# Two attentions of a decoder taken in two passes over the batches, with steps of two heads by two batches

## The chip, the cores and the metric

The kernel runs on one core of one Trainium2 chip. The metric is the device time of one execution in microseconds (us). The engines are named as the profile names them: PE is TensorE (matmuls; its weight loads are PEld), DVE is VectorE, ACT is ScalarE, POOL is GpSimd and SP is SyncE, which here only issues loads.

## The reference

A decoder of two layers over x of 4 batches by 256 tokens by 256 features (fp32), each sublayer followed by a residual add and a layer norm. The two parts that are changed are the causal self-attentions, 16 heads of 128:

```
# layer 0
q, k, v = query @ w_q + b_q, query @ w_k + b_k, query @ w_v + b_v     # 256 -> 16 heads x 128
logits = einsum('bthd,bThd->bhtT', q, k) * rsqrt(128) - 1e10 * (not causal)
out = einsum('bhtT,bThd->bthd', softmax(logits), v).reshape(B, T, 2048) @ w_o + b_o
# layer 1: 4 key/value heads, each for 4 query heads; no biases
q, k = apply_rotary(q, cos, sin), apply_rotary(k, cos, sin)
out = (softmax(causal(q k^T / sqrt(128))) v * head_scale).reshape(...) @ Wo
```

Between them stand a graph attention that keeps, in each row of a similarity matrix (1024 x 256), the entries not below the 76th largest (its search runs beside layer 0's attention), and 32 masked experts; after layer 1's attention come a second cross attention and 16 + 4 experts.

## The kernel before

Every fp32 product is made of three: an operand is split into a high part that TensorE multiplies in one pass and a low part, and `mm3` (lines 109 to 111) issues high x high, low x high and high x low. So every weight is loaded raw (L373), split by POOL into high (L388) and low (L391), and used by PE.

Both attentions run the function `attention`. Its **step** is one head of all four batches; four heads make a **group**, of which there are four, and a group's weights are loaded, split and used once. A **unit** is one PSUM bank of 512 columns: a projection to one head's queries or keys for two batches (6 products), half a head's output of probabilities by values, called pv (two batches), or one bank of output (24 products 256 wide for two token tiles). In layer 0 a step has four projection units (k, k, q, q); in layer 1 only the first head of a group has keys, so one step has four and three have two. Units take turns in a ring of three PSUM banks, 5 to 7, numbered through the program (`first`, `number`, `ring_bank`); `claim` on PE waits until the unit three numbers before has been taken (semaphore `s_taken`). Units that don't exist at the edges are counted by `skip`. Banks 0 to 2 hold a step's scores, 3 and 4 the transposed probabilities.

On PE a step is: `scores` of the next head (L662 to L671: causal mask, products by 128 and 256 columns), projections of the head after that, `transposes` of this head's probabilities (L686) in three banks, and `pv` (L705, L706). In layer 0 three of the four units stand ahead of the first two transposed banks and the fourth ahead of the last. In layer 1 the projection of a group's first head comes after pv (`late`). A group ends with the next group's values (8 tiles of 6 products, layer 0 alone; layer 1 makes all values before its loop) and `output`: 8 tiles x 4 heads x 3 = 96 products 256 wide.

The other engines, in the order of their queues:
- DVE: `peaks` (L929) of the next scores; takes the projection units (layer 0 adds biases, L915 and L917; layer 1 multiplies by cosines and sines, L906 and L908, into the tile `sim`); `inverse` (L936); the low half of pv (`a_ot_lo`, L947); values (L922); the output's add to x (L953). In layer 0 its gaps are filled with the search for the threshold: `threshold` (L962 to L978), 20 operations for each of eight tiles of rows, alternately the 8 largest (MAX8) and their removal (MATCH_REPLACE8). Each head carries 5 of them; another 20 stand between the values and output units of a group. One tile is searched ahead of the loop: 4 operations with the projections, 16 with the eight value tiles. `keep` applies threshold and sigmoid to the similarities, `symmetric` adds their transposes (L1001).
- ACT: `exps` (L808), the copies of transposed probabilities `pt` (L814), the high half of pv (`a_ot_hi`, L823 and L825), and `norm` (L836), which multiplies probabilities by the inverse sums. Ahead of the loop it copies the value tiles (L872). In layer 1 it copies each group's value columns out of `all_vals` (L876).
- POOL: `split_proj` for each head, `split_v` and `split_o` for each group, and in layer 1 the rotation's add (L545) of every projection unit.
- SP: waits for the splits that free the raw tiles and loads the next group's v, q, k and then o.

The last group's output is made apart (`last_output`), over PSUM banks 0 to 3, which are opened by a product with zeros (L732): heads 0 and 1 during the last step's pt, head 2 and, in layer 0, the transposes of the kept similarities (L748), then head 3.

Three of the four groups run in a hardware loop on each engine (`Fori`), the fourth is written out behind it, so semaphore values and some addresses are computed in registers.

## Time and profile before

| | us |
|---|---|
| median of 3 runs | 976.03 |
| lowest and highest | 974.88, 978.35 |
| the profiled execution, by the device's time | 976.53 |
| its span, first to last instruction | 974.6 |
| PE, PEld busy in the span | 905.7, 755.1 |
| DVE, ACT, POOL busy in the span | 651.1, 417.5, 388.1 |
| TensorE's mean granted clock, share of full speed | 0.965 |

The profile is of one execution. The busy time of an engine is what its instructions took; it is idle while it waits for a semaphore. A row of the timeline has its start, its duration, the engine, the line, what it writes and reads, the shapes, and in brackets how long the engine was idle before it and which instruction ended the wait. Matmuls overlap, so the distance of two starts is what a matmul costs, not the duration.

### The profile page before, as it was taken

To read this page: it belongs to the slowest core of one execution; us is meant where nothing else is said; L and a number is where in the kernel's file an instruction comes from. 1 tells how busy PE (TensorE), PEld (TensorE's weight loads), DVE (VectorE), ACT (ScalarE), POOL (GpSimd) and SP (SyncE) were. 2 spreads that over 40 slices of the span, in tenths; PEclk is the share of its full clock that TensorE was granted. 3 is DMA by queue.
4 is the path that set the end of the run, shared out by engine and by line. 5 is a ranking of instruction groups with operands and counts; after the bars stand their busy time and mean duration, and the time that the engine had idled before them with its cause. 6 is when DMAs were issued, how large, how long until landed. Compare 5 with 4: busy or idle time off the path is not lost. (4 is left out here: it accounts for less than half of the span.)

```text
span 974.6 us, 16748 instructions
## 1 busy us (share of the span) xinstructions
PE 905.7 (93%) x5146; PEld 755.1 (77%) x5146; DVE 651.1 (67%) x1444; ACT 417.5 (43%) x1185; POOL 388.1 (40%) x367
## 2 busy tenths in 40 slices
PE   6899999999999779999969999999998689999995
PEld 4688888898898657777747888787887468888885
DVE  3466676776767779888875766668473755555555
ACT  4166336436428121111025865657574533233232
POOL 2976142041010242223333452434430238777773
PEclk9899999999999879999979999999999879999998
DMA  6012011000000331220000000000000001111111
GB/s 185 23 44 87 1 43 43 0 22 0 0 1 1 91 126 47 69 71 29 1 0 28 2 23 27 22 27 0 22 1 13 22 12 48 48 48 48 48 38 44
DMA packets 38420, 34.21 MB, mean 35 GB/s; under 512 B 4384, under 2 KB 34032, under 8 KB 38384
## 3 DMA queue, kind: packets, MB, share of 16 engines
q1 hardware_dynamic: 38384, 33.76, 11.4%
q8 instruction: 19, 0.31, 0.1%
q14 instruction: 17, 0.14, 0.0%
HBM read 32.70 MB, written 1.05 MB: 35 GB/s over the span
## 5 line engine op out<-in xcount | busy, mean ns | idle before, releaser
L808 ACT ACTIVATE a_probs<-bank,a_neg_peak 128x128 f32<-128x128 f32 (+1 forms) x256 | 103.1, 425 | 104.5 <-DVE a_neg_peak L929 104.5
L1415 DVE SCALAR_TENSOR_TENSOR b_acc<-bank,b_gate,b_acc 128x256 f32<-128x256 f32 x256 | 111.5, 479 | 14.0 <-PE bank L1326 7.6
L1325 PE MATMUL bank<-b_w,xt_hi 128*128 128x512 f32 x256 | 103.9, 406 | 0.1
L1326 PE MATMUL bank<-b_w,xt_lo 128*128 128x512 f32 x256 | 102.5, 400 | 0.0
L836 ACT ACTIVATE a_probs<-a_probs,a_row_inv 128x128 f32<-128x128 f32 (+1 forms) x256 | 91.8, 447 | 4.0 <-DVE a_row_inv L936 4.0
L929 DVE TENSOR_REDUCE a_neg_peak<-bank 128x2 f32<-128x512 f32 (+1 forms) x96 | 65.1, 689 | 29.4 <-PE bank L671 15.2
L545 POOL TENSOR_TENSOR a_queries<-sim 128x512 f32<-128x512 f32 x32 | 40.9, 1279 | 104.4 <-DVE sim L908 103.6
L814 ACT ACTIVATE a_probs_t<-bank 128x512 f32<-128x512 f32 x96 | 54.0, 597 | 57.0 <-PE bank L686 56.7
L705 PE MATMUL bank<-a_probs_t,a_vals 128*128 128x256 f32 x256 | 76.4, 380 | 0.0
L1735 DVE TENSOR_TENSOR d_h<-d_silu,bank 128x512 f32<-128x512 f32 x40 | 27.5, 688 | 73.0 <-PE bank L111 72.8
L109 PE MATMUL bank<-a_wo_hi,a_ot_hi 128*128 128x256 f32 x256 | 73.6, 287 | 0.0
L1530 POOL TENSOR_TENSOR d_h_lo<-d_h,d_h_hi 128x512 fp32r<-128x512 f32 x40 | 51.8, 1296 | 53.4 <-ACT d_h_hi L1649 39.9
L110 PE MATMUL bank<-a_wo_lo,a_ot_hi 128*128 128x256 f32 x256 | 71.9, 281 | 0.0
L111 PE MATMUL bank<-a_wo_hi,a_ot_lo 128*128 128x256 f32 x256 | 71.9, 281 | 0.0
L670 PE MATMUL bank<-a_keys,a_queries 128*128 128x256 f32 x256 | 71.3, 400 | 0.0
L1283 POOL TENSOR_TENSOR b_masked<-b_raw,tern 128x1024 bf16<-128x1024 f32 x16 | 34.3, 2149 | 80.6 <-PE bank L1314 80.6
L1742 DVE SCALAR_TENSOR_TENSOR x<-bank,d_gate,x 128x256 f32<-128x256 f32 x160 | 64.5, 477 | 2.6 <-PE bank L111 0.2
L109 PE MATMUL bank<-xt_hi,d_w_hi 128*128 128x512 f32 x160 | 63.9, 400 | 0.0
L110 PE MATMUL bank<-xt_lo,d_w_hi 128*128 128x512 f32 x160 | 63.9, 399 | 0.0
L111 PE MATMUL bank<-xt_hi,d_w_lo 128*128 128x512 f32 x160 | 63.8, 399 | 0.0
L1356 ACT ACTIVATE b_w<-bank 128x1024 fp32r<-128x1024 bf16 x16 | 16.4, 1026 | 100.4 <-PE bank L1314 100.3
L1325 PEld LDWEIGHTS bank<-b_w,xt_hi 128*128 128x128 f32 x256 | 49.0, 192 | 12.0 <-DVE b_acc L1415 0.4
(271 smaller groups left out, 2464.4 us busy)
## 6 DMA issues: line engine op xcount, KB each, us to landing
b_raw<-_L_ffn_expert_masks_dram SPq DMA_DIRECT2D x32, 256.0 KB, 2.8
d_raw<-in_L_ffn_we_dram SPq DMA_DIRECT2D x48, 128.0 KB, 2.2
a_raw_k<-in_L_attn_w_k_dram SPq DMA_DIRECT2D x4, 512.0 KB, 4.7
a_raw_q<-in_L_attn_w_q_dram SPq DMA_DIRECT2D x4, 512.0 KB, 3.9
a_raw_v<-in_L_attn_w_v_dram SPq DMA_DIRECT2D x4, 512.0 KB, 5.1
a_raw_o<-in_L_attn_w_o_dram SPq DMA_DIRECT2D x4, 512.0 KB, 3.6
a_raw_q<-in_L_attn_Wq_dram SPq DMA_DIRECT2D x4, 512.0 KB, 4.1
a_raw_o<-in_L_attn_Wo_dram SPq DMA_DIRECT2D x4, 512.0 KB, 3.5
```

What stands on the lines that cost most here:

```text
L109: nc.tensor.matmul(out, l_hi, r_hi, start=start, stop=False)
L110: nc.tensor.matmul(out, l_hi, r_lo, start=False, stop=False)
L111: return nc.tensor.matmul(out, l_lo, r_hi, start=False, stop=stop)
L670: nc.tensor.matmul(out, queries[:, b * T + P:(b + 1) * T], keys[:, b * T:b * T + width], start=True, stop=False)
L705: nc.tensor.matmul(out, vals[:, 2 * b, s], probs_t[:, at:at + T], start=True, stop=False)
L808: nc.scalar.activation(probs[h % 2][:, i, at:at + width], c.banks[i][:, at:at + width], ACT.Exp, bias=neg_peak[:, n:n + 1], accum_out=row_ ...
L836: last = nc.scalar.activation(part, part, ACT.Copy, scale=row_inv[:, h % 2, n + r:n + r + 1])
L929: nc.vector.tensor_reduce(neg_peak[:, n:n + rows], c.banks[i][:].rearrange("p (r k) -> p r k", r=rows), AX.X, ALU.max, negate=True).then_i ...
L1325: nc.tensor.matmul(out, c.xt_hi[:, k, cols], w[j][:, k], start=k == 0, stop=False)
L1326: last = nc.tensor.matmul(out, c.xt_lo[:, k, cols], w[j][:, k], start=False, stop=k == KC - 1)
L1415: last = nc.vector.scalar_tensor_tensor(acc[e][:, t], c.banks[t % RING][:, e * D:(e + 1) * D], g, acc[e][:, t], ALU.mult, ALU.add)
L1742: last = nc.vector.scalar_tensor_tensor(c.x[:, t], c.banks[4 + u][:, (t % 2) * D:(t % 2 + 1) * D], g, c.x[:, t], ALU.mult, ALU.add, accum_ ...
```

## The change

`attention` is written anew around a step of **two heads by two batches**. The sixteen pairs of head and half are 8 pairs of heads for batches 0 and 1, and then the same 8 for batches 2 and 3: 16 steps as before, `PASS_STEPS` = 8 a pass. A group is still four heads, thus `STEPS` = 2 steps, and there are eight groups: each group's weights are loaded and split in both passes. Values of a group are 4 tiles, not 8, and its output 48 products, not 96. Step and unit numbers are Python numbers; the loops, registers, `skip` and the group copy of values are gone. `ring_units` numbers the ring.

In layer 1, a step of a group's first pair has three units (k, q, q: one key head serves both heads), the other step two; four of the eight value tiles are made at the start (two ahead of step 0's scores and two after), four in step 6. In layer 0 the search is 10 operations a step in steps 0 to 13, five pairs, and the first tile's 16 operations lie over 4 value tiles; `keep` works on all eight tiles in step 14. `last_output` has two banks, not four. SP loads q, k, v, o. POOL's preparation of the keys for the graph attention is spread over four steps.

**POOL, layer 1, around the first split of output weights (`a1_wo`).** `a1_queries` and `a1_keys` are rotations, `sim` their source; `a1_raw_*` are loaded weights. Before:

```order
L544 REGISTER_ALU
L545 TENSOR_TENSOR a1_queries<-sim 128x512
L544 REGISTER_ALU
L545 TENSOR_TENSOR a1_queries<-sim 128x512
L537 ISA
L388 TENSOR_TENSOR a1_wo_hi<-a1_raw_o,one 128x1024
L389 REGISTER_ALU
L391 TENSOR_TENSOR a1_wo_lo<-a1_raw_o,a1_wo_hi 128x1024
L544 REGISTER_ALU
L545 TENSOR_TENSOR a1_queries<-sim 128x512
L544 REGISTER_ALU
L545 TENSOR_TENSOR a1_queries<-sim 128x512
```

and after:

```order
L578 TENSOR_TENSOR a1_keys<-sim 128x512
L578 TENSOR_TENSOR a1_queries<-sim 128x512 x2
L390 TENSOR_TENSOR a1_wo_hi<-a1_raw_o,one 128x1024
L393 TENSOR_TENSOR a1_wo_lo<-a1_raw_o,a1_wo_hi 128x1024
L390 TENSOR_TENSOR a1_wk_hi<-a1_raw_k,one 128x256
L390 TENSOR_TENSOR a1_wq_hi<-a1_raw_q,one 128x2x256
L393 TENSOR_TENSOR a1_wk_lo<-a1_raw_k,a1_wk_hi 128x256
L393 TENSOR_TENSOR a1_wq_lo<-a1_raw_q,a1_wq_hi 128x2x256
L578 TENSOR_TENSOR a1_queries<-sim 128x512 x2
```

The split of the next group's k and q weights now stands between the split of o and the two rotations that follow it, and SP issues the load of these q and k after that of o.

**ACT, layer 0, from the first exps to the loop.** `a_vals` are value tiles, `a_row_inv` the inverse sums. Before:

```order
L808 ACTIVATE a_probs,a_row_sum<-bank,a_neg_peak 128x128 x4
L808 ACTIVATE a_probs,a_row_sum<-bank,a_neg_peak 128x256 x4
L872 ACTIVATE a_vals<-bank 128x512 x8
L836 ACTIVATE a_probs<-a_probs,a_row_inv 128x128 x4
L836 ACTIVATE a_probs<-a_probs,a_row_inv 128x256 x4
```

and after:

```order
L827 ACTIVATE a_probs,a_row_sum<-bank,a_neg_peak 128x128 x4
L827 ACTIVATE a_probs,a_row_sum<-bank,a_neg_peak 128x256 x4
L869 ACTIVATE a_vals<-bank 128x512 x4
L855 ACTIVATE a_probs<-a_probs,a_row_inv 128x128 x4
L855 ACTIVATE a_probs<-a_probs,a_row_inv 128x256 x4
```

Four copies of values stand ahead of the first normalising where eight stood.

**DVE, the end of layer 0's attention.** `a_raw_q` and `a_raw_k` hold the sigmoids there, `thr` the thresholds. Before:

```order
L988 TENSOR_SCALAR a_raw_k<-a_raw_k,quarter 128x1024
L991 SCALAR_TENSOR_TENSOR sim<-sim,thr,a_raw_q 128x256 x4
L991 SCALAR_TENSOR_TENSOR sim<-sim,thr,a_raw_k 128x256 x3
L976 MATCH_REPLACE a_work<-a_top,a_work 128x256
L974 MAX a_top<-a_work 128x8
L976 MATCH_REPLACE a_work<-a_top,a_work 128x256
L974 MAX a_top<-a_work 128x8
L978 COPY thr<-a_top 128x1
L991 SCALAR_TENSOR_TENSOR sim<-sim,thr,a_raw_k 128x256
L947 SCALAR_TENSOR_TENSOR a_ot_lo<-bank,bias_t,a_ot_hi 128x512 x2
L1001 TENSOR_TENSOR sim<-sim,bank 128x512 x4
L953 TENSOR_TENSOR x<-x,bank 128x512 x4
```

and after:

```order
L951 SCALAR_TENSOR_TENSOR a_ot_lo<-bank,bias_t,a_ot_hi 128x512 x2
L987 TENSOR_SCALAR a_raw_q<-a_raw_q,quarter 128x1024
L987 TENSOR_SCALAR a_raw_k<-a_raw_k,quarter 128x1024
L990 SCALAR_TENSOR_TENSOR sim<-sim,thr,a_raw_q 128x256 x4
L990 SCALAR_TENSOR_TENSOR sim<-sim,thr,a_raw_k 128x256 x4
L951 SCALAR_TENSOR_TENSOR a_ot_lo<-bank,bias_t,a_ot_hi 128x512 x2
L999 TENSOR_TENSOR sim<-sim,bank 128x512 x4
L958 TENSOR_TENSOR x<-x,bank 128x512 x2
```

The search has left the last steps, and the last output is two adds.

The core of the diff:

```diff
--- before.py
+++ after.py
...
+PASS_STEPS, STEPS = HEADS // 2, GROUP // 2
+PAIRS_OF_HEADS = 2 * PASS_STEPS
...
-    def units(self, h):
-
-        if self.rope and h % GROUP:
-            return [("q", 0), ("q", 1)]
+    def units(self, s):
+
+        if self.rope:
+            return [("k", 0), ("q", 0), ("q", 1)] if s % 2 == 0 else [("q", 0), ("q", 1)]
         return [("k", 0), ("k", 1), ("q", 0), ("q", 1)]
...
+def ring_units(units, rope):
+
+
+    number = {}
+
+    def add(step, s, count):
+        for u in range(count):
+            number[step, s, u] = len(number)
+
+    def proj(s):
+        if s < PAIRS_OF_HEADS:
+            add("proj", s, len(units(s)))
+
+    proj(0)
+    proj(1)
+    if not rope:
+        add("v", 0, NT // 2)
+    for s in range(PAIRS_OF_HEADS):
+        late = rope and s % STEPS
+        if not late:
+            proj(s + 2)
+        add("pv", s, 2)
+        if late:
+            proj(s + 2)
+        if rope and s == PASS_STEPS - 2:
+            add("v", 1, NT // 2)
+        if s % STEPS and s < PAIRS_OF_HEADS - 1:
+            if not rope:
+                add("v", (s + 1) // STEPS, NT // 2)
+            add("o", s // STEPS, 2)
+    return number
...
-                with sp.Fori(0, GROUPS - 1) as g:
+                for g in range(1, LAST_GROUP + 1):
+                    sp.wait_ge(s_split_proj, g * STEPS)
+                    weights.load(sp, "q", g)
+                    weights.load(sp, "k", g)
                     if not rope:
-                        sp.wait_ge(s_split_v, g + 1)
-                        weights.load(sp, "v", g + 1)
-                    sp.wait_ge(s_split_proj, g * GROUP + GROUP)
-                    weights.load(sp, "q", g + 1)
-                    weights.load(sp, "k", g + 1)
-                    sp.wait_ge(s_split_o, g + 1)
-                    weights.load(sp, "o", g + 1)
+                        sp.wait_ge(s_split_v, g)
+                        weights.load(sp, "v", g)
+                    sp.wait_ge(s_split_o, g)
+                    weights.load(sp, "o", g)
...
+                for s in range(LAST + 1):
+                    if s % STEPS:
+                        split_o(s // STEPS)
+                    if s + 3 <= LAST:
+                        split_proj(s + 3)
+                    if s + 2 <= LAST:
+                        rotate(s + 2)
+                    if s % STEPS == 0 and s < LAST - 1 and not rope:
+                        split_v(s // STEPS + 1)
+                    if not rope and s % STEPS and s // STEPS < 4:
+                        split_keys(s // STEPS)
+                    if not rope and s == 9:
+                        ternary()
...
                 def output(g):
                     pe.wait_ge(s_split_o, g + 1)
-                    for u in range(OU):
-                        if u % (OU // 2) == 0:
-                            pe.wait_ge(s_taken, taken(g, ("pv", GROUP - 1), u // (OU // 2)))
-                        bank = claim(g, "o", u)
+                    pe.wait_ge(s_taken, taken("pv", g * STEPS + 1, 1))
+                    for u in range(2):
+                        bank = claim("o", g, u)
...
+                def last_output(heads):
+
+                    pe.wait_ge(s_split_o, LAST_GROUP + 1)
+                    pe.wait_ge(s_exp, PAIRS_OF_HEADS * NT)
+                    pe.wait_ge(s_taken, taken("pv", LAST - 1 + (heads.stop - 1) // 2, (heads.stop - 1) % 2))
+                    for u in range(2):
...
+                proj(0, range(len(units(0))))
+                if rope:
+                    first_values(range(0, 2))
+                scores(0)
+                proj(1, range(len(units(1))))
+                if rope:
+                    first_values(range(2, 4))
+                    pe.wait_ge(s_vals, NT // 2)
+                else:
+                    values(0)
+                for s in range(LAST + 1):
+                    late = rope and s % STEPS
+                    count = len(units(s + 2)) if s + 2 <= LAST else 0
+                    early = 0 if rope or not count else count - 1
+                    if s < LAST:
+                        scores(s + 1)
+                    else:
+                        last_output(range(0, 2))
+                    if not late:
+                        proj(s + 2, range(0, early))
+                    if early:
+                        transposes(s, range(0, 2))
+                    if not late:
+                        proj(s + 2, range(early, count))
+                    transposes(s, range(2 if early else 0, 3))
+                    pv(s)
+                    if late:
+                        proj(s + 2, range(count))
+                    if rope and s == PASS_STEPS - 2:
+                        values(1)
+                    if s % STEPS and s < LAST:
                         if not rope:
-                            values(g)
-                        output(g)
-                    else:
-                        last_output(g, range(0, 3), range(2, 3))
-                        if not rope:
-                            kept_transposes(g)
-                        last_output(g, range(3, 4), range(0, 3))
-                        last_output(g, range(0, 4), range(3, 4))
-
-                proj(-1, GROUP, range(len(units(GROUP))))
-                if rope:
-                    all_values(range(0, NT // 2))
-                scores(-1, GROUP)
-                proj(-1, GROUP + 1, range(len(units(GROUP + 1))))
-                if rope:
-                    all_values(range(NT // 2, NT))
-                    pe.wait_ge(s_vals, NT)
-                else:
-                    values(-1)
-                with pe.Fori(0, GROUPS - 1) as g:
-                    turn(g, True)
-                turn(GROUPS - 1, False)
+                            values(s // STEPS + 1)
+                        output(s // STEPS)
+                last_output(range(2, 3))
+                if not rope:
+                    kept_transposes()
+                last_output(range(3, 4))
...
+                PART = 2 * ROUNDS // STEPS
...
+                for u in range(len(units(0))):
+                    proj(0, u)
+                peaks(0)
+                for u in range(len(units(1))):
+                    proj(1, u)
                     threshold(NT - 1, u, u + 1)
                 if not rope:
-                    skip(-1, ("pv", GROUP - 1), 2)
-                search, rest = GROUP, 2 * ROUNDS - GROUP
-                if rope:
-                    skip(-1, "o", OU)
-                dve.wait_ge(s_taken, number(-1, "v", 0) + RING)
-                for u in range(VU):
-                    if not rope:
+                    search, rest = len(units(1)), 2 * ROUNDS - len(units(1))
+                    for u in range(NT // 2):
                         dve.wait_ge(s_vals, u + 1)
-                    dve.sem_inc(s_taken, 1)
-                    threshold(NT - 1, search + rest * u // VU, search + rest * (u + 1) // VU)
-                if not rope:
-                    skip(-1, "o", OU)
-                for i in range(3):
-                    inverse(-1, GROUP, i)
+                        dve.sem_inc(s_taken, 1)
+                        threshold(NT - 1, search + rest * u // (NT // 2), search + rest * (u + 1) // (NT // 2))
+                inverses(0)
                 if not rope:
                     dve.wait_ge(s_residual, 1)
-                with dve.Fori(0, GROUPS - 1) as g:
-                    turn(g, True)
-                turn(GROUPS - 1, False)
+                for s in range(LAST + 1):
+                    late = rope and s % STEPS
+                    count = len(units(s + 2)) if s + 2 <= LAST else 0
+                    tile, search = s // STEPS, s % STEPS * PART
+                    if s < LAST:
+                        peaks(s + 1)
+                    if not late:
+                        for u in range(count):
+                            proj(s + 2, u)
+                            if s < 2 * (NT - 1):
+                                threshold(tile, search + 2 * u, search + 2 * u + 2)
+                        if s < 2 * (NT - 1):
+                            threshold(tile, search + 2 * count, search + PART)
+                        if s < LAST:
+                            inverses(s + 1)
+                    pv(s)
+                    if late:
+                        for u in range(count):
+                            proj(s + 2, u)
+                        if s < LAST:
+                            inverses(s + 1)
+                    if not rope and s == LAST - 1:
+                        keep(range(NT))
+                    if rope and s == PASS_STEPS - 2:
+                        for u in range(NT // 2):
+                            values(1, u)
+                    if s % STEPS and s < LAST:
+                        if not rope:
+                            for u in range(NT // 2):
+                                values(s // STEPS + 1, u)
+                        for u in range(2):
+                            output(s // STEPS, u, ring_bank("o", s // STEPS, u))
+                if not rope:
+                    symmetric()
+                for u in range(2):
+                    output(LAST_GROUP, u, c.banks[u])
```

## Rows read from the trace of the kernel before

**Rows 1.** Stages: us, PE, PEld, DVE, ACT, POOL busy (count), PEclk, DMA share, GB/s

```profile
55.88:312.80 256.92, 255.33 (x1505) 219.31 (x1505) 179.92 (x421) 137.01 (x437) 68.00 (x69) 1.00 0.07 23
312.80:332.20 19.40, 18.40 (x144) 17.55 (x144) 14.85 (x30) 6.86 (x15) 0.00 (x0) 1.00 0.01 3
...
505.90:530.86 24.96, 23.52 (x106) 18.24 (x107) 14.77 (x24) 8.87 (x27) 9.04 (x8) 1.00 0.00 1
530.86:734.76 203.90, 194.18 (x1227) 166.76 (x1228) 133.28 (x232) 138.28 (x438) 79.76 (x72) 1.00 0.06 18
734.76:752.00 17.24, 16.22 (x128) 15.36 (x128) 5.74 (x9) 6.87 (x15) 0.00 (x0) 1.00 0.00 1
```

**Rows 2.** PE timeline, layer 0: output, next turn's scores, projection, next head, third turn

```profile
118.41 0.28 PE L109 MATMUL bank<-a_wo_hi,a_ot_hi 128*128 128x256 f32 x1
...
129.93 0.39 PE L662 MATMUL bank<-causal,ident_bf 128*128 128x512 bf16 x1
...
133.14 0.48 PE L109 MATMUL bank<-xt_hi,a_wk_hi 128*128 128x512 f32 x1
...
142.76 0.38 PE L662 MATMUL bank<-causal,ident_bf 128*128 128x512 bf16 x1
...
203.97 0.39 PE L662 MATMUL bank<-causal,ident_bf 128*128 128x512 bf16 x1
```

**Rows 3.** PE timeline, layer 0: first value tile and first scores of the loop

```profile
44.57 0.47 PE L109 MATMUL bank<-a_wv_hi,xt_hi 128*128 128x512 f32 x1 [0.94 <-DVE a_queries L915]
...
55.88 0.39 PE L662 MATMUL bank<-causal,ident_bf 128*128 128x512 bf16 x1
```

**Rows 4.** ACT timeline, layer 0: first value copy, normalising, transposed copy

```profile
46.24 0.60 ACT L872 ACTIVATE a_vals<-bank 128x512 f32<-128x512 f32 x1 [6.28 <-PE bank L111]
...
57.73 2.88 ACT L836 ACTIVATE a_probs<-a_probs,a_row_inv 128x128 f32<-128x128 f32 x8 [1.06 <-DVE a_row_inv L936]
...
64.02 1.09 ACT L814 ACTIVATE a_probs_t<-bank 128x512 f32<-128x512 f32 x2 [0.21 <-PE bank L686]
```

**Rows 5.** DVE timeline, layer 0: two operations of the search, one pair apart

```profile
319.61 0.43 DVE L974 MAX8 a_top<-a_work 128x8 f32<-128x256 f32 x1
...
320.67 0.43 DVE L974 MAX8 a_top<-a_work 128x8 f32<-128x256 f32 x1
```

**Rows 6.** PE timeline, end of layer 0: first zero product, last pv

```profile
312.80 0.38 PE L732 MATMUL bank<-zero,ident_bf 128*128 128x512 bf16 x1 [1.34 <-issue]
...
319.53 0.38 PE L705 MATMUL bank<-a_probs_t,a_vals 128*128 128x256 f32 x1
```

**Rows 7.** DVE timeline, end of layer 0: low halves of last heads

```profile
313.31 1.41 DVE L947 SCALAR_TENSOR_TENSOR a_ot_lo<-bank,bias_t,a_ot_hi 128x512 fp32r<-128x512 f32 x2 [0.41 <-ACT a_ot_hi L825]
...
321.85 0.75 DVE L947 SCALAR_TENSOR_TENSOR a_ot_lo<-bank,bias_t,a_ot_hi 128x512 fp32r<-128x512 f32 x1
```

**Rows 8.** PE timeline, layer 1: three starts of scores, a late projection

```profile
517.62 0.39 PE L662 MATMUL bank<-causal,ident_bf 128*128 128x512 bf16 x1 [0.21 <-POOL a_queries L545]
...
530.86 0.39 PE L662 MATMUL bank<-causal,ident_bf 128*128 128x512 bf16 x1 [0.96 <-ACT a_all_vals L872]
...
567.14 0.39 PE L662 MATMUL bank<-causal,ident_bf 128*128 128x512 bf16 x1 [1.48 <-POOL a_queries L545]
...
574.70 0.48 PE L109 MATMUL bank<-xt_hi,a_wq_hi 128*128 128x512 f32 x1
```

**Rows 9.** POOL timeline, layer 1: two rotations, and the split of output weights

```profile
563.62 1.27 POOL L545 TENSOR_TENSOR a_queries<-sim 128x512 f32<-128x512 f32 x1 [0.85 <-DVE sim L908]
565.74 1.26 POOL L545 TENSOR_TENSOR a_queries<-sim 128x512 f32<-128x512 f32 x1 [0.85 <-DVE sim L908]
566.97 1.89 POOL L388 TENSOR_TENSOR a_wo_hi<-a_raw_o,one 128x1024 fp32r<-128x1024 f32 x1
568.94 2.36 POOL L391 TENSOR_TENSOR a_wo_lo<-a_raw_o,a_wo_hi 128x1024 fp32r<-128x1024 f32 x1
```

**Rows 10.** POOL timeline, layer 0: first split after loads of q, k

```profile
68.46 0.61 POOL L388 TENSOR_TENSOR a_wk_hi<-a_raw_k,one 128x256 fp32r<-128x256 f32 x1 [5.28 <-DMA a_raw_k<-in_L_attn_w_k_dram]
```

536 lines of the change are left out of this document (210 added, 326 removed).

## The prediction, made before the changed kernel ran

> **What bounds the kernel now.** I read the busy time by stage first [rows 1]. The change touches five stages: layer 0's attention (55.88 to 312.80 us) and its end (to 332.20), the start of layer 1's attention (505.90 to 530.86), its body (to 734.76) and its end (to 752.00). In all five PE is busy for 94% to 99% at a full granted clock, and the next engine, DVE or ACT, for 40% to 77%. So PE's own sequence sets the time, and only two things can move it: another amount of matmul work, or another amount of waiting. The reader should see how little waiting there is to take away: 256.92 - 255.33 = 1.6 us in layer 0's body, 203.90 - 194.18 = 9.7 us in layer 1's, and 1.0, 1.4 and 1.0 us in the three short stages.
>
> Then PE's timeline inside a turn [rows 2]. A step of layer 0 lasts 142.76 - 129.93 = 12.83 us, of which scores are 3.21 (to 133.14). The 96 output products last 129.93 - 118.41 = 11.52 us, 0.12 each. A projection unit (six products 512 wide) is 1.41 us: eight value tiles of the same six products take 55.88 - 44.57 = 11.31 us [rows 3]. The two passes keep each product's shape, and the same number of them: 16 heads by 4 batches become 16 pairs by 2 by 2. **Matmul work: 0.** What is left are five places where PE's queue meets another engine in a new order.
>
> **1. Start of layer 0: +1.2.** The first value tile now waits for an earlier claim in the ring; the 0.94 us that it waited for DVE [rows 3] and a little more go: -1.1, so it starts near 43.5. Four tiles stand there, not eight, and take 5.64 us less; they return in the eighth group, so this is no gain, but they were a cover. Behind them DVE has 16 search operations for the last tile, which it may begin as the tiles are copied (a first copy starts 1.67 us after its tile, 46.24 - 44.57, and takes 0.60 [rows 4], so near 45.8). A pair of a search takes 1.06 us [rows 5], eight pairs 8.5 us, to 54.3. Only then come the inverses and ACT's normalising of step 0. Before, that normalising began at 57.73 and the first copy of transposed probabilities at 64.02, 6.3 later, of which 0.2 was a wait [rows 4]. Now: 54.3 + 6.1 = 60.4, and the third group of transposes, which needs a bank back, some 0.6 later at 61.0. Without a wait PE would be there at 49.1 (four tiles from 43.5) + 3.2 of scores + 3 x 1.41 + 0.8 (two banks of transposes; three banks and pv are 12.83 - 3.21 - 5.64 = 4.0) + 1.41 = 58.7. Wait 2.3; with -1.1, **+1.2**. Bounds: -1.1 if the search hides fully, +3 if the value tiles' own waits hold the search up by 2 more.
>
> **2. Body of layer 0: 0.** Registers, branches and the copies of group values go. They were on no path: after the back branch PE's first product stands at 129.93 without a wait, and the first turn and the second take the same, 129.93 - 55.88 = 74.05 and 203.97 - 129.93 = 74.04 us [rows 2, 3]. The search is spread as ten operations a step instead of five and twenty in a group's end; DVE's step is then five pairs of 1.06 (5.3) [rows 5], nine operations over 512 columns at the 0.75 or 0.70 of such rows [rows 7] (three peaks, four biases, two low halves: 6.5) and three inverses (0.5): 12.3 us against PE's 12.83. That is a cover of 0.5 us; where it fails, values are claimed late, up to 1.5 us once in the stage. The doubled weight traffic and splits lie under a group's 2 x 12.83 + 11.4 = 37 us. I take 0, bounds -0.5 and +1.5.
>
> **3. End of layer 0: +2.6.** This stage lost 48 output products, 5.76 us, but they are now made in step 13's group, so they cancel. What else: two zero products fewer (-0.4); the last output's first part waits for the last low half of the pair before. Before, it began at 312.80 with its operands long there; the two low halves of the step before end at 313.31 + 1.41 = 314.72 [rows 6, 7]: +2.0. The next part waits for head 2, whose low half comes 321.85 + 0.75 - 319.53 = 3.07 us after its product begins [rows 6, 7], where PE's other work covers 2.5: +0.6. DVE's final adds follow later by 0.4. Sum 2.0 + 0.6 + 0.4 - 0.4 = **+2.6**, bounds +0.5 (the low halves are early, as DVE has less to do) and +3.5.
>
> **4. Start of layer 1: +2.2.** Scores of step 0 need all rotations of their units on POOL. These come at a pitch of 565.74 - 563.62 = 2.12 us [rows 9], against 1.41 for a unit. Before, four units and four tiles stood ahead, and PE waited 0.21 [rows 8] at 517.62. Now three units and two tiles: PE is free at 505.9 + 7.1 = 513.0, and the third rotation ends one pitch before the old fourth, 517.4 - 2.1 = 515.3. PE waits 2.3 to 2.5. Scores of step 1 begin two tiles earlier after those of step 0 than the old 530.86 - 517.62 = 13.24: at 515.5 + 13.24 - 2.8 + 0.1 = 526.1. That is 4.8 earlier, but one unit and four tiles, 7.0 us, are put off into the body: **+2.2**, bounds 0 and 3.
>
> **5. Body of layer 1: 0.** Before, three times a step of four units ended in a wait of 1.48 us for the last rotation [rows 8]. Now six steps of three units do; each saves one difference of pitches: 1.48 - (2.12 - 1.41) = 0.77. 3 x 1.48 = 4.4 against 6 x 0.77 = 4.6. In the other steps a longer chain stands on POOL. The split of the output weights (1.89 + 2.36 = 4.25 [rows 9]) is directly ahead of the split of new query and key weights, whose load is issued only when the load of output weights has been. The nearest row: POOL idle for 5.28 us [rows 10] for the load of q and k, 1 MB. Here o, q and k are 1152 KB: by bytes 5.9, which I take; the bounds are 5.28 and, by three transfers instead of two, 7.9. The split itself is 0.61 x (1 + 2.36/1.89) = 1.4 for k and half of 4.25 for q, 3.5. Then two rotations, 2.5: 4.25 + 5.9 + 3.5 + 2.5 = 16.15 us. PE needs them after 574.70 - 567.14 = 7.56 us [rows 8], two units (2.82) and 48 output products (5.76): 16.14. It just fits, six times (steps 1, 3 to 11); at 5.28 there is 0.6 to spare, at 7.9 it is 2.0 late each time. I take 0; bounds -4.6 (the short waits vanish, too) and +12.
>
> **6. End of layer 1: +2.2**, as in 3 without DVE's late adds; bounds 0 and 3.
>
> **Sum.** 1.2 + 0 + 2.6 + 2.2 + 0 + 2.2 = +8.2 us. Against the profiled execution's 976.53 us that is 984.7; this execution lies 0.5 above the median of its runs, 976.03, so 984.2.
>
> **The rivals.** *POOL's chain binds.* If the load takes more than 6 us, each of six steps is late; halfway to the upper bound 6 x 1.0 = 6 more, 990.2, at the bound 996. For it: the chain has no slack by my sum, and DVE in layer 0 has 0.5 per step. Against: rotations may start before I have them. *No measurable change.* Starts and ends cost what I forecast, but the waits of layer 1's body are covered, since a three-unit step leaves DVE and POOL a whole unit less work: 8.2 - 5.8 = 2.4, 978.4. Here 5.8 is the 4.4 of the three long waits and 1.4 of shorter ones in the stage's 9.7 of idle time [rows 1]. For it: a busier odd step can absorb an even step's lag. Against: the rotation stands last in the step in either form. *Faster.* Starts and ends cost nothing (each hides under the work that is deferred), and the body gives its 5.8 us: 976.0 - 5.8 = 970.2. This is the case if PE reaches the low halves and rotations no earlier than they are ready; by the rows behind terms 3 and 4 it gets there 2 us too early each time.
>
> There is a rule for which written-out loops should pay. In this trace the branch back cost PE nothing visible: no wait at 129.93, and equal turns [rows 2, 3]. A gain from it is bounded by the 1.6 us that PE idles in layer 0's body, over three turns. The Trainium skill, "Runtime: NRT & Kernel Launch", section "Instruction fetch mechanics", says that a taken branch to a target outside the window forces a fetch before execution goes on, and that kernels therefore prefer full unrolling. By it the sum would be at most 1.6 us lower in layer 0; the trace does not agree that there was such a stall.
>
> **How the numbers follow.** The forecast, 981 to 987: 0.50. POOL's chain or DVE's binding, 987 to 996: 0.20. Within 0.3%, some 973.1 to 979.0, about what a measurement of this kernel can tell from no change: 0.17. Faster, 967 to 973: 0.08. Worse than 996, several bounds at once: 0.05. The range of 976 to 993 leaves out about 0.2: the 0.08 of faster, 0.04 of the unchanged case, and 0.08 of the two upper ones. Slower by over 0.3%: 0.50 + 0.20 + 0.05 = 0.75.
>
> **What would show it.** In the profile after: step 0's third transposes waiting for ACT by 2 us; PE's first zero product waiting for DVE's low halves at both ends; scores of layer 1's step 0 waiting 2.5 us for POOL; in its body six waits of 0.8 us after three-unit steps, and after output products none or short ones. It is wrong if waits of over 1 us stand after output products (POOL's chain), if DVE is what values wait for in layer 0, or if PE's busy time in the stages changes by more than 2 us (matmul work was not equal), or if weight loads twice as frequent lengthen matmuls.

## The result, and the profile after

| | us |
|---|---|
| before, median (4 runs, 974.88 to 978.35) | 975.5 |
| changed kernel, median (4 runs, 985.37 to 990.64) | 989.49 |
| ratio, 95% interval | 1.0129 (1.0102 to 1.0157) |
| profiled executions, by the device's time | 976.53 and 990.19 |
| their spans | 974.6 and 988.4 |

The change makes the kernel slower by 1.3%. The forecast was 984.2 with a range of 976 to 993. The sign and the range hold, and so do the places but one: the body of layer 1 was forecast at 0 and moved by -1.4. The size does not hold: 8.2 us were forecast, and the two spans differ by 13.8.

The changed kernel's PE timeline, layer 0: scores of steps 1 and 2, and between them the last four transposes of step 0; scores of step 15, and the last output's first zero product.

```profile
49.88 0.39 PE L692 MATMUL bank<-causal,ident_bf 128*128 128x512 bf16 x1
...
62.38 0.33 PE L717 MATMUL bank<-ident,a_probs 128*128 128x128 f32 x1 [1.85 <-ACT a_probs_t L833]
...
65.50 0.38 PE L692 MATMUL bank<-causal,ident_bf 128*128 128x512 bf16 x1
...
311.70 0.39 PE L692 MATMUL bank<-causal,ident_bf 128*128 128x512 bf16 x1
...
322.91 0.38 PE L759 MATMUL bank<-zero,ident_bf 128*128 128x512 bf16 x1 [3.41 <-DVE a_ot_lo L951]
```

Layer 1: the first projection, scores of steps 0 and 1, scores after a step of three units, after output products, of step 15, and the zero product.

```profile
512.05 0.47 PE L111 MATMUL bank<-xt_hi,a_wk_hi 128*128 128x512 f32 x1 [0.54 <-PEq L1225]
...
521.58 0.60 PE L692 MATMUL bank<-causal,ident_bf 128*128 128x512 bf16 x1 [2.29 <-POOL a_queries L578]
...
533.79 0.38 PE L692 MATMUL bank<-causal,ident_bf 128*128 128x512 bf16 x1 [1.49 <-ACT a_vals L869]
...
575.08 0.39 PE L692 MATMUL bank<-causal,ident_bf 128*128 128x512 bf16 x1 [0.58 <-POOL a_queries L578]
...
592.13 0.39 PE L692 MATMUL bank<-causal,ident_bf 128*128 128x512 bf16 x1 [0.97 <-POOL a_queries L578]
...
739.98 0.39 PE L692 MATMUL bank<-causal,ident_bf 128*128 128x512 bf16 x1
...
751.20 0.58 PE L759 MATMUL bank<-zero,ident_bf 128*128 128x512 bf16 x1 [3.40 <-DVE a_ot_lo L951]
```

For the balance, the same marks of the kernel before (last scores of each layer, first projection of layer 1; the start of step 1 in layer 1 is in rows 8):

```profile
303.66 0.38 PE L662 MATMUL bank<-causal,ident_bf 128*128 128x512 bf16 x1
...
505.95 0.48 PE L109 MATMUL bank<-xt_hi,a_wk_hi 128*128 128x512 f32 x1 [0.99 <-DVEq L892]
...
725.62 0.38 PE L662 MATMUL bank<-causal,ident_bf 128*128 128x512 bf16 x1
```

and the adds of the last output to x that end the stages, first of the kernel before, then of the changed one (DVE timeline):

```profile
329.33 2.84 DVE L953 TENSOR_TENSOR x<-x,bank 128x512 f32<-128x512 f32 x4 [1.91 <-PE bank L111]
...
749.23 2.73 DVE L953 TENSOR_TENSOR x<-x,bank 128x512 f32<-128x512 f32 x4 [3.46 <-PE bank L111]
```

```profile
337.22 1.28 DVE L958 TENSOR_TENSOR x<-x,bank 128x512 f32<-128x512 f32 x2
...
764.39 1.37 DVE L958 TENSOR_TENSOR x<-x,bank 128x512 f32<-128x512 f32 x2 [1.16 <-PE bank L113]
```

Where the 13.8 us lie. 48 output products (5.76 us) moved out of each end into the body ahead, and one unit and four tiles (7.05 us) out of layer 1's start; the table adds them back, so that a row shows waiting and pace alone.

| stage, from mark to mark | before | after | moved | difference | forecast |
|---|---|---|---|---|---|
| layer 0, scores 1 to scores 2 | 12.84 | 65.50 - 49.88 = 15.62 | | +2.8 | +1.2 |
| layer 0, body | 12.83 a step | 12.83 a step | | 0 | 0 |
| layer 0, last scores to last add | 332.17 - 303.66 = 28.51 | 338.50 - 311.70 = 26.80 | +5.76 | +4.0 | +2.6 |
| layer 1, first projection to scores 1 | 530.86 - 505.95 = 24.91 | 533.79 - 512.05 = 21.74 | +7.05 | +3.9 | +2.2 |
| layer 1, scores 1 to last scores | 725.62 - 530.86 = 194.76 | 739.98 - 533.79 = 206.19 | -12.81 | -1.4 | 0 |
| layer 1, last scores to last add | 751.96 - 725.62 = 26.34 | 765.76 - 739.98 = 25.78 | +5.76 | +5.2 | +2.2 |

The rest, -0.7, lies in the set-up, the first value tile (0.1) and the experts between, which nothing touched. The profiles count 5146 matmuls before and 5142 after, the four zero products fewer, so no matmul work was added, though PE's busy time in the whole span went from 905.7 to 908.3 us.

The reader should see the waits first. Those of the forecast are there, with about the sizes that it worked out: 1.85 at the third transposes ([rows 4] was read for 2.3), 3.41 and 3.40 at the zero products (1.34 before, [rows 6], plus the forecast's 2.0), 2.29 for the third rotation, 0.58 six times (forecast 0.77), and one of 0.97 after output products. Yet the stages lost 6 us more than these waits. What else is there shows in the busy time by stretch. Columns are those of rows 1, and the last but two is the granted clock.

```profile
319.50:322.90 3.40, 0.01 (x1) 0.02 (x1) 1.87 (x5) 3.40 (x13) 0.00 (x0) 1.00 0.00 0
...
322.90:326.00 3.10, 3.09 (x16) 2.89 (x17) 3.03 (x7) 1.74 (x5) 0.00 (x0) 0.62 0.00 0
...
521.60:525.00 3.40, 3.40 (x13) 2.94 (x14) 0.69 (x1) 0.35 (x2) 3.32 (x4) 0.50 0.00 0
...
747.80:751.20 3.40, 0.00 (x1) 0.03 (x2) 1.74 (x4) 3.40 (x13) 0.00 (x0) 0.87 0.00 0
...
751.20:754.20 3.00, 3.00 (x14) 2.82 (x15) 0.00 (x0) 1.73 (x5) 0.00 (x0) 0.50 0.00 0
```

Behind the waits of 3.4 and 2.3 us the granted clock reads 0.62, 0.50 and 0.50: PE ran for 3 to 6 us at or near 1.2 GHz instead of 2.4. In [rows 1] it is 1.00 in all of these stages. The 24 products of the last output's first part stood at a pitch of 205 and 249 ns.

The last unexpected line is DVE's copy of the last tile ahead of its search, 3.06 us against 0.28 for the same copy in the kernel before; beside it the POOL instruction with which it ends.

```profile
39.82 3.06 DVE L969 COPY a_work<-sim 128x256 f32<-128x256 f32 x1
...
38.06 4.67 POOL L624 TENSOR_TENSOR x<-x,rows 128x2048 f32<-128x2048 f32 x1
```

### The profile page after: what moved, and what is told of

The parts are those of the page before. It is cut to its first block and busy times, and to the rows that moved or that the text cites. A ratio compares the mean times of both kernels' runs of the same rounds, so it can differ in the third digit from the quotient of the medians.

```text
span 988.4 us, 15705 instructions
## 1 busy us (share of the span) xinstructions
PE 908.3 (92%) x5142; PEld 757.4 (77%) x5142; DVE 656.3 (66%) x1452; ACT 410.7 (42%) x1173; POOL 492.2 (50%) x399
## 3 DMA queue, kind: packets, MB, share of 16 engines
HBM read 45.81 MB, written 1.05 MB: 47 GB/s over the span
## 5 line engine op out<-in xcount | busy, mean ns | idle before, releaser
L390 POOL TENSOR_TENSOR a_wk_hi<-a_raw_k,one 128x512 fp32r<-128x512 f32 (+1 forms) x24 | 21.6, 900 | 99.6 <-DMA a_raw_k<-in_L_attn_w_k_dram 46.7
L717 PE MATMUL bank<-ident,a_probs 128*128 128x128 f32 x384 | 53.7, 276 | 6.7 <-ACT a_probs_t L833 6.4
```

## The experiments

The first six experiments ran once each. The four runs of the changed kernel alone spread over 5.3 us, so a span by itself decides little, and each reading rests on the stages of the trace.

The marks need care. In the traces of the experiments the product that writes the mask ahead of the scores (the `bank<-causal` row above) mostly has no record, and the mark is then the first product of the scores, 0.22 us later. The idle time in brackets in front of it is too long by the same 0.22 (0.39 at half clock). In the changed kernel that product stands at 311.93 (last scores of layer 0), 534.01 (scores 1 of layer 1) and 740.21 (last scores). By these marks the changed kernel has 26.56 us for the end of layer 0, 21.96 for the start of layer 1, 206.20 for its body and 25.55 for its end. The experiments are compared with these.

### The half clock behind a wait

The theory is that the ends cost more than forecast since PE's clock falls in the wait. Idle matmuls (products of a constant tile into a bank whose content nobody needs then) fill the waits. In layer 1 they first wait for the first value tile to be copied, and the scores come no later for it:

```diff
                     else:
+                        keep_warm(c, 12)
                         last_output(range(0, 2))
...
                     first_values(range(0, 2))
+                    pe.wait_ge(s_vals, 1)
+                    keep_warm(c, 8)
                 scores(0)
```

> The changed kernel with idle matmuls put where PE waits: 12 ahead of the last output of each attention (there PE waits 3.41 and 3.40 us for DVE's low halves, and the granted clock then reads 0.62 and 0.50) and 8 ahead of layer 1's first scores (2.29 us of waiting, then 0.50). No operand of the reference's work is moved. Theory, the clock: a part of what the ends cost is not the wait but the half clock after it. The clock stays at 1.00; the 24 products and two zero products of the first part of the last output take 3.3 us as before the change, not 4.85 (layer 0) and 5.95 (layer 1), and layer 1's first scores 3.2, not 4.86. Together 1.6 + 2.7 + 1.6 = 5.9 us less, span 982.5. Rival, the wait alone: the products are slow because of what else runs there; span within 1 us of 988.4.

Measured: 983.79 us in one run, span 982.0, 6.4 shorter. PE's first zero product in layer 0, and the stretches after it and after the same one of layer 1:

```profile
320.86 0.38 PE L759 MATMUL bank<-zero,ident_bf 128*128 128x512 bf16 x1 [0.81 <-DVE a_ot_lo L954]
```

```profile
320.00:323.00 3.00, 2.19 (x18) 2.07 (x18) 2.93 (x7) 2.60 (x8) 0.00 (x0) 1.00 0.00 0
...
747.00:750.00 3.00, 2.63 (x22) 2.57 (x23) 0.23 (x1) 2.10 (x6) 0.00 (x0) 1.00 0.00 0
```

The clock stays at 1.00, and the 24 products stand at 137 and 133 ns. The ends are 25.00 and 22.87 us instead of 26.56 and 25.55, the start of layer 1 is 20.30 instead of 21.96: -1.6, -2.7 and -1.7, together 5.9, as expected. The waits themselves are no shorter, for the zero product comes as late after the last scores as before. So the half clock was 6 us of the 13.8, and most of the rest is waiting. That the span is shorter by nearly the same 6.4 is chance: the set-up was 2.0 shorter, the body of layer 1 0.9 longer and the experts between 0.6 longer.

The other runs show that the fall is not certain. The two waits of 3.40 to 3.41 us at the zero products stand unchanged in five profiles (this kernel's, and those of the experiments on the add, the search, the loads and the split scores below); in seven of the ten cases the 24 products behind them stood at 199 to 249 ns, in three at 133 to 137. The wait of 1.83 to 1.85 at step 0 stands in six profiles; behind it the clock stayed in four (the changed kernel's among them) and fell in two (the next experiment and that on the split scores). The wait of 2.3 at layer 1's start stands unfilled in five; the clock fell in four and stayed in one (the experiment on the search). With 24 x 67 ns = 1.6 us for a fall at an end, that may be a part of why the runs of this kernel spread over 5.3 us; only one of its four runs has a trace, so this is not shown.

### POOL's add and DVE's copy

```diff
                 if rope:
                     rotate(1)
-                else:
-                    nc.gpsimd.tensor_tensor(c.x[:], c.x[:], c.rows[:, ROW_BO].unsqueeze(1).broadcast_to([P, NT, D]), ALU.add).then_inc(s_residual, 1)
                 for s in range(LAST + 1):
                     if s % STEPS:
                         split_o(s // STEPS)
+                    if not rope and s == 1:
+                        nc.gpsimd.tensor_tensor(c.x[:], c.x[:], c.rows[:, ROW_BO].unsqueeze(1).broadcast_to([P, NT, D]), ALU.add).then_inc(s_residual, 1)
```

DVE's wait for it moves from ahead of step 0 to ahead of its first add of an output.

> The changed kernel with POOL's add of the output bias to x (4.67 us, 38.06 to 42.73) moved into step 1, where POOL waits for a load. Theory: DVE's copy of the last tile (39.82, 3.06 us against 0.28 before) waits for this POOL instruction to end, and so the key copy behind it is late, the first value tile waits for it (0.87 us), and the search and the normalising of step 0 start late. The copy takes 0.28, the wait of 0.87 goes, the first normalising starts near 54.8 instead of 55.76; span 0.9 us shorter. Rival, the copy is long for another reason (a cold start of DVE's copy, its source): 3 us still, no change of the span.

Measured: 988.37 us, span 986.6. DVE's copy, then PE's wait at the transposes of step 0 and the stretch behind it:

```profile
40.12 0.28 DVE L969 COPY a_work<-sim 128x256 f32<-128x256 f32 x1
```

```profile
61.13 0.33 PE L717 MATMUL bank<-ident,a_probs 128*128 128x128 f32 x1 [1.84 <-ACT a_probs_t L833]
```

```profile
61.10:63.00 1.90, 1.87 (x8) 1.68 (x9) 1.74 (x5) 1.06 (x2) 1.42 (x1) 0.60 0.94 248
...
63.00:66.00 3.00, 3.00 (x14) 2.63 (x14) 2.69 (x11) 0.69 (x1) 0.55 (x1) 0.68 0.93 356
```

The copy takes 0.28, the first value tile no longer waits, and scores 1 come 14.5 us after scores 0 instead of 15.6: the first half of the theory holds, with 1.1 us. The first normalising starts at 54.5 instead of 55.8. But the gain did not reach the next mark. The wait of 1.84 at the transposes stayed, and in this execution the clock fell behind it (0.60, 0.68), so scores 2 came 16.8 us after scores 1. The span is 1.8 shorter mainly because the clock of layer 1's end did not fall here (22.79 us instead of 25.55). As a change of its own the experiment is inconclusive; as a look at the copy it is clear. That it was the POOL instruction, and not its place in the code, is also borne out by the second such copy of the changed kernel, which took 0.74 us and ended 0.15 after a POOL split; in the six later ones POOL stood idle and they took 0.28. In the kernel with all mends (below), where POOL's splits stand at other times, five of the eight copies took 0.54 to 1.94 us, and each of the five ended some 0.15 us after a POOL split. The longest:

```profile
92.14 1.94 DVE L991 COPY a_work<-sim 128x256 f32<-128x256 f32 x1
...
91.52 2.41 POOL L393 TENSOR_TENSOR a_wv_lo<-a_raw_v,a_wv_hi 128x1024 fp32r<-128x1024 f32 x1
```

The Trainium skill, "SBUF — State Buffer", section "Who interferes with whom", says that a copy on VectorE in a two-port mode and a GpSimd operation exclude each other for a whole instruction, and that the later one waits. The traces agree for these copies (3.06, 0.74 and 0.54 to 1.94 us, ending with POOL's). They do not for the copy in the kernel before, which took 0.28 us in the middle of a tensor-by-scalar operation on POOL. Which mode the copies ran in, no trace shows.

### The search of the last tile

The 16 operations between the value tiles go to the ends of groups 0 and 1, with scratch tiles of their own:

```diff
                     for u in range(NT // 2):
                         dve.wait_ge(s_vals, u + 1)
                         dve.sem_inc(s_taken, 1)
-                        threshold(NT - 1, search + rest * u // (NT // 2), search + rest * (u + 1) // (NT // 2))
...
                                 values(s // STEPS + 1, u)
+                                if s < 4:
+                                    threshold(NT - 1, 4 * s + u, 4 * s + u + 1)
                         for u in range(2):
                             output(s // STEPS, u, ring_bank("o", s // STEPS, u))
+                            if not rope and s < 4:
+                                threshold(NT - 1, 4 * s + 4 + 2 * u, 4 * s + 6 + 2 * u)
```

> The changed kernel with 16 of the 20 search operations of the last tile taken out from between the first value tiles and put in the ends of groups 0 and 1 (8 each, with own scratch tiles), where DVE idles. Theory: these 16 operations hold the first inverses (55.55) and with them ACT's normalising, exps and copies, for which PE waits 0.35 and 1.85 us at the transposes of step 0. Both waits go, step 0 of layer 0 lasts 12.9 us, not 15.6 (scores to scores 49.88 to 65.50); span 2.2 to 2.7 us shorter. Rival: ACT's own chain of exps and copies binds there; the wait of 1.85 stays over 1 us.

Measured: 983.38 us, span 981.6. PE has no wait left at the transposes of step 0, and scores 2 follow scores 1 after 12.8 us instead of 15.62 (49.44 to 62.26). The term is 2.8, as expected; the search was what held the first inverses, and ACT's own chain was not. The other 4 us of the shorter span are not the search's. The clock stayed at 1.00 behind the same wait of 3.40 at layer 1's end (2.7 us) and behind the wait at its start (1.7). The set-up and the experts were 1.5 shorter, and against that the body of layer 1 was 2.0 longer, for a reason that the experiment on the loads shows.

```profile
747.68 0.38 PE L760 MATMUL bank<-zero,ident_bf 128*128 128x512 bf16 x1 [3.40 <-DVE a_ot_lo L952]
```

```profile
748.00:751.00 3.00, 3.00 (x26) 2.93 (x26) 0.00 (x0) 1.40 (x4) 0.00 (x0) 1.00 0.00 0
```

### The order at the last step but one

```diff
                     if s == LAST - 1:
-                        exps(s + 1)
-                    pv(s)
+                        exps(s + 1, (0,))
+                        pv(s, (0,))
+                        exps(s + 1, (1,))
+                        pv(s, (1,))
+                        exps(s + 1, (2,))
```

That is ACT; DVE takes inverses and low halves in turn in the same way, and PE's first part of the last output is made head by head.

> The changed kernel with another order at step 14 of both layers: ACT takes a bank of exps and a high half in turn, DVE an inverse and a low half in turn, and PE's last output begins with head 0 of the pair as soon as its low half is there, its banks claimed one by one. Theory: PE's 3.4 us of waiting is ACT's whole step of exps ahead of the high halves. The first zero product comes near 1 us after pv, not 3.4; the clock stays at 1.00; transposes of the last step start near 324.3 instead of 327.76 in layer 0 and 752.7 instead of 757.15 in layer 1; span 7 to 8 us shorter. Rival: the last step's transposes wait for normalising anyway (which is later by one high half), so only 2 us each are won, span 984.

Measured: 980.93 us, span 979.1, 9.3 shorter. PE timeline, layer 0:

```profile
319.58 0.38 PE L759 MATMUL bank<-zero,ident_bf 128*128 128x512 bf16 x1 [0.87 <-issue]
...
323.19 0.30 PE L717 MATMUL bank<-ident,a_probs 128*128 128x128 f32 x1 [0.15 <-ACT a_probs L858]
```

The zero product waits 0.87 us, not 3.41, and the transposes stand 0.15 behind ACT's normalising. The end of layer 0 is 333.95 - 311.12 = 22.83 us (26.56 in the changed kernel by the same marks), that of layer 1 758.38 - 737.58 = 20.80 (25.55): -3.7 and -4.8. Of these the clock is 1.6 and 2.7 by the run with idle products, the rest, some 2.1 us each, is waiting. The rival, that only 2 us are won at each end, is refuted. The two ends are 8.5 of the span's 9.3; the set-up, the experts and the body of layer 1, which was 2.3 longer here, make up the rest.

### Rotations in layer 1

```diff
-                        pe.wait_ge(s_rope, PROJ_BEFORE[s + 1])
+                        pe.wait_ge(s_rope, PROJ_BEFORE[s + 1] - 1)
...
                     for b in range(B):
+                        if rope and b == 2:
+                            second(range(0, 2))
+                            pe.wait_ge(s_rope, PROJ_BEFORE[s + 1])
```

`second` makes the scores of bank 1 or 2; DVE and ACT take bank 1 first.

> The changed kernel where, in layer 1, the scores of a step begin when the first head's rotations are done, and wait for the last rotation only behind the first six score products and their masks (bank 1 ahead of the rest of bank 0; peaks, exps, inverses and normalising follow in that order). Theory: the six waits of 0.58 to 0.8 us after steps of three units, the long one at layer 1's start (2.29) and those after output products (0.97, and 1.7 to 1.9 in other runs of this form) are all waits for the last rotation, and 1.5 us of scores that don't need it can lie in them. The short waits go, the start's becomes under 1 us and its half clock with it (1.6); layer 1's span from first projection to last scores is 8 us shorter than 227.9. Rival: the rotations on DVE and POOL set the pitch, so that the wait is only put behind the first scores: under 2 us won.

Measured: 978.99 us, span 977.2. PE timeline, the first scores of step 0 and of step 5:

```profile
518.94 0.27 PE L712 MATMUL bank<-a_keys,a_queries 128*128 128x128 f32 x1 [0.43 <-POOL a_queries L581]
...
586.13 0.27 PE L712 MATMUL bank<-a_keys,a_queries 128*128 128x128 f32 x1 [1.47 <-POOL a_queries L581]
```

A step of three units now takes 11.9 us instead of 12.65, the start's wait is 0.43 + 0.23 (the first of them with the 0.22 of the missing mask record) instead of 2.29, and its clock stays. The mask product of scores 1 has its record here, at 528.92, and the first product stands 0.23 later. From scores 1 to the last scores it is 730.70 - 529.15 = 201.55 us instead of 206.20, which is 4.6 shorter, and from the first projection to scores 1 it is 528.92 - 511.27 = 17.65 instead of 21.74, 4.1 shorter: 8.7 together, 8 expected. Of the 4.1, some 1.7 are the clock, by the run with idle products. One wait is left, 1.47 us at 586.13, which brings the next experiment.

### The load behind POOL's idle time

SP loads q and k of the next group before o of the present one:

```diff
                 for g in range(1, LAST_GROUP + 1):
-                    sp.wait_ge(s_split_proj, g * STEPS)
-                    weights.load(sp, "q", g)
-                    weights.load(sp, "k", g)
+                    for ahead in ((1, 2) if g == 1 else (g + 1,)):
+                        if ahead <= LAST_GROUP:
+                            sp.wait_ge(s_split_proj, ahead * STEPS)
+                            weights.load(sp, "q", ahead)
+                            weights.load(sp, "k", ahead)
```

> The changed kernel where SP loads a group's q and k weights before the output weights of the group ahead, as soon as their raw tiles are free. Theory: POOL's idle time of 5.4 to 6.8 us ahead of a split of k and q (layer 1, steps 1 to 11) is only the order of the loads, and it is what makes the waits after output products (0.97 us in one of six steps in the profiled run; 0.3 to 1.9 in the others' traces). POOL no longer waits there for a load, these waits are 0, and layer 1's body (533.79 to 739.98) is 1 to 3 us shorter; the six waits of 0.58 after three-unit steps stay. Rival, the load is not what binds: the same body within 0.5 us.

Measured: 987.87 us, span 986.1. POOL's timeline of the changed kernel, and of this one, where the split of k begins:

```profile
585.90 0.62 POOL L390 TENSOR_TENSOR a_wk_hi<-a_raw_k,one 128x256 fp32r<-128x256 f32 x1 [6.59 <-DMA a_raw_k<-in_L_attn_Wk_dram]
```

```profile
549.20 2.36 POOL L393 TENSOR_TENSOR a_wo_lo<-a_raw_o,a_wo_hi 128x1024 fp32r<-128x1024 f32 x1
551.51 0.62 POOL L390 TENSOR_TENSOR a_wk_hi<-a_raw_k,one 128x256 fp32r<-128x256 f32 x1
```

POOL waits for no load, and every step of two units with output products takes 15.90 us; in the changed kernel they took 15.89 to 17.05. The body is 739.60 - 534.91 = 204.69 us instead of 206.20, 1.5 shorter, and the waits after three-unit steps stay. So the loads' order did set the wait of 0.97, in the one step where POOL waited 6.59 us. Of the other five such steps POOL waited 5.39 to 5.55 us in four, without a wait of PE, and 6.76 in the one behind which four value tiles stand, which hid it.

The changed kernel's profile was a mild case. The runs on the idle products, the add, the search and the order at the end have the same code in layer 1's body, and there it took 207.1, 206.9, 208.2 and 208.5 us, with one or two waits of 1.2 to 1.7 us after output products (the 0.22 taken off). Each of these stands behind a wait of POOL of 6.8 to 7.3 us for the load. The longest of the experiment on the search, PE and POOL:

```profile
708.15 0.27 PE L697 MATMUL bank<-a_keys,a_queries 128*128 128x128 f32 x1 [1.84 <-POOL a_queries L579]
...
701.73 0.61 POOL L390 TENSOR_TENSOR a_wk_hi<-a_raw_k,one 128x256 fp32r<-128x256 f32 x1 [7.25 <-DMA a_raw_k<-in_L_attn_Wk_dram]
```

Against 204.7 us the loads' order is therefore worth 1.5 to 3.8 us, from one execution to another.

### Written-out loops alone

The kernel before with `for g in range(GROUPS - 1)` in place of `Fori` in both attentions:

```diff
-                with pe.Fori(0, GROUPS - 1) as g:
+                for g in range(GROUPS - 1):
                     turn(g, True)
```

> The kernel before, both attentions' loops written out (three turns more of the same code on each engine, numbers in place of registers), nothing else. Theory: the hardware loops cost nothing, since PE waits for nothing there: ratio to before 0.999 to 1.001, and the same waits of 1.48 us in layer 1. Rival, from the rule that a taken branch makes the engine fetch code before it goes on: 1 to 2 us faster in each attention, ratio 0.997.

Measured: 975.23 us (10 runs, 972.98 to 976.18), ratio 0.9986, interval 0.9975 to 0.9996. That lies between the two theories, and clear of no change by little. Layer 0 turns as before (35.58 us against 35.57 for the last step and the group's end). The body of layer 1 is 192.75 us instead of 194.76. There the steps are 0.1 shorter each, and in two of three groups the output products stand at 113 ns instead of 118, 0.4 us a group. Nothing in it stands at the loop's turn. So the branch, as far as this trace shows, cost nothing. That the registers cost the 0.1 a step, where several engines pass work to and fro, would fit, but no run separates them from the rest of the loop; why products keep one pitch or the other is open, too.

### All mends together, and the old form mended

> The changed kernel with all of the mends at once: POOL's residual add in step 1, 16 search operations in the ends of groups 0 and 1, the interleaved order at step 14 of both layers, the split scores of layer 1, and q and k weights loaded a group earlier. Theory, the terms add, as they lie in different places: 0.9 + 2.8 + (9.3 less 1 of jitter) + 8 + 1 = 21 us off 988.4, span 967 to 970, so faster than the kernel before by 0.5% to 0.8%. Rival, another resource (DVE's rotations, the exps) is next in layer 1: 973 to 977, no better than before.

The edits are the five above in one kernel. Measured: 967.0 us (4 runs, 966.55 to 968.18), ratio to the kernel before 0.9905, interval 0.9889 to 0.9922; span 965.5. PE timeline: the zero products of both layers.

```profile
317.30 0.38 PE L771 MATMUL bank<-zero,ident_bf 128*128 128x512 bf16 x1 [0.88 <-issue]
...
732.52 0.38 PE L771 MATMUL bank<-zero,ident_bf 128*128 128x512 bf16 x1 [1.05 <-ACT a_probs L842]
```

The waits are 0.88 and 1.05. Of the changed kernel's 988.4 us 22.9 are gone, 21 were expected, so the terms add within 2 us. The body of layer 1 is 200.1 us, and no wait of over 0.3 us is left in it.

> The kernel before, its loops written out, with the split scores of layer 1 (the first half of the batches' scores ahead of the wait for the last rotation). It asks whether the two passes are worth anything by themselves, once both forms have the mends that fit them: the mended form of two passes took 0.9905 of before. Theory, the passes only move waits: the three waits of 1.48 us in layer 1 go as well here, 973.0 - 4.4 = 968.6 span, ratio 0.994; the two-pass form with its five mends then stands 3 us lower, by what its search and its ends save. Rival, the waits of 1.48 are put behind the first scores: ratio 0.998, as the written-out form.

Measured: 970.86 us (5 runs, 969.27 to 971.5), ratio 0.9944, interval 0.9931 to 0.9958. The three waits of 1.48 are gone: the step they stood in takes 13.3 us instead of 14.93, or 14.78 with the loops alone written out. The two-pass form is the better by 3.9 us of the medians, but the comparison is not even, for it has five mends against one here: another order of the tail and of the search was not tried in the old form. Nor do the attentions account for that gain. By the one profile of each, the spans of 965.5 and 967.5 us differ by 2.0, and the stretches from the first scores of layer 0 to the last add of layer 1 differ by 1.1; the other 0.9 lie behind, in code that is the same. So whether two passes are worth anything by themselves stays open.

## Why the prediction was right, and by how much it missed

**What bounds the kernel, and the matmul work.** PE's own sequence did set the time, and the matmul work was the same: 5146 matmuls before, 5142 after. But the sign that the prediction gave for unequal work, PE's busy time in the stages changed by more than 2 us, did appear: the end of layer 1 had 23.77 us, 18.0 without the 5.76 that were moved, and has 20.80 now. It is the half clock that stretches busy time, so the sign was not one of work alone.

**Start of layer 0, forecast +1.2, measured +2.7.** The wait at the third transposes was forecast at 2.3 and is 1.85 + 0.35. The part of this term that failed is "the 0.94 us that it waited for DVE and a little more go: -1.1". The claim did move to a key copy, but that copy was late, and the tile waits 0.87. The prediction allowed nothing for the copy that opens the search, though the change puts a 4.67 us add on POOL beside it; POOL's queue was read for its order, not for what runs beside what.

**Body of layer 0, 0.** Right to 0.01 us a step. The cover was mis-sized on the safe side: DVE is busy for 9.6 to 9.9 us of a step without output products, not 12.3, which leaves 3 us and not 0.5.

**End of layer 0, +2.6, measured +4.0, and end of layer 1, +2.2, measured +5.2.** The mechanism and the wait were right: 3.41 and 3.40 us, 2.07 more than before, against "+2.0"; the wait for head 2 is 0.35. The term was mis-sized by the clock: 1.6 us in one, 2.7 in the other. The prediction did not ask what a wait of 3.4 us does to what follows it.

**Start of layer 1, +2.2, measured +3.9.** The wait of "2.3 to 2.5" is 2.29. Scores behind it ran at half clock, 1.7 us more, and that is the miss. Without the clock the two ends and this start come to 2.5, 2.5 and 2.2 us, against 2.6, 2.2 and 2.2 forecast.

**Body of layer 1, 0, measured -1.4.** The six waits were forecast at 0.77 and are 0.58; the written-out code is worth 2.0 in the old form, which the prediction put at nothing from the trace of layer 0 alone. POOL's chain "just fits": it fits in five steps and misses by 0.97 in one, with POOL idle for 5.4 to 6.8 us where 5.9 was taken. The experiment on the loads shows that this rival was real and worth 1.5 us in this profile, and up to 3.8 in the others, not 6; in five other profiles the prediction's sign of it, a wait of over 1 us after output products, did appear. That the sum of the body came so near 0 is luck: the waits after three-unit steps were 0.9 less than before, the written-out code some 2.0 (if it is worth as much in the new form, which no run shows), and POOL's chain 1.5 more.

**The rivals.** The unchanged and the faster case fell because starts and ends cost what they were forecast to, and more. The upper case, 987 to 996, is where the time lies, but not by its mechanism: of the 13.8 us POOL's chain gave 1.5, the clock gave 6. What a wait does to the products behind it was in none of the cases.

By the rule of the Trainium skill that was weighed ("Runtime: NRT & Kernel Launch", "Instruction fetch mechanics"), taken branches cost fetch time and written-out code pays. In the run on written-out loops it paid 1.1 us of the medians in the whole kernel, within the bound of 1.6 that was given for layer 0; but it came in layer 1, and not at the turns.

## What to carry to other kernels

Where PE bounds a kernel, a new wait of the size of those here (1.8 to 3.4 us) should be priced twice: once for itself, and once for the matmuls behind it, which ran at half clock here in most cases (1.2 to 2.7 us each). Where a rewrite halves a stage at an edge of a loop, the cover of everything that ran beside it is halved too: both starts and both ends here can be read so, and each became shorter by another order alone. A chain that just fits by mean durations should be given a price all the same: the load that it hung on took POOL from 5.4 to 7.3 us of waiting, and one execution showed 1.5 us where others showed 3.8. And when an instruction is moved on one engine, its neighbours at the same time on POOL and DVE should be looked up before its old duration is used.

## What the runs showed of the hardware

- TensorE's granted clock fell from 1.00 to 0.50 to 0.68 behind waits of 1.84, 2.29 and 3.40 us, and did not fall behind others of 1.85, 2.29 and 3.40 in the same or nearly the same code (it fell behind 2 of 6, 4 of 5 and 7 of 10 of them); behind the waits of 0.3 to 1.5 us in the attention stages of the kernel before and the changed one it stayed. Filling a wait with idle products kept it in all three places.
- A copy on DVE from SBUF to SBUF (128x256, 0.28 us) took 0.54 to 3.06 us when a tensor-by-tensor operation ran on POOL, and ended with it. While POOL ran a tensor-by-scalar operation in the kernel before (39.17 to 41.11 us), the same copy at 40.15 took 0.28; the runs on written-out loops and on the old form mended show the same.
- Full groups of output products of the same shape stand at 120 ns in layer 0 and at 113, 114 or 118 in layer 1; in the kernel before two of three groups had 118 and one 113. No run tells why.
